# Summing edge messages by node: features by nodes, without a transpose, and one VectorE loop

## The diff under test

The tile sum swaps its operands: three slices of 128 of `prod` are loaded as weights, and `hot` is streamed, so `bank_c` holds features by nodes. The sums are then in the form that `fold` wants: ScalarE copies them from `bank_c` straight to `aggT`, and the transposes, `bank_t`, `agg` and a semaphore pair go; each window's output comes one window sooner. `carry` is changed in the same way. TensorE keeps the bank's number in a register, and the branch for a quad without a new window comes first. VectorE uses `spread_pair` in all 196 bodies, in one loop; `pair` goes.

```diff
 def tile_sum(n, j, q):
     freed = {(0, 1), (1, 1)}
-    op = nc.tensor.matmul(bank_c[:, bass.ds(q, 1), 0:FEAT].rearrange("p o f -> p (o f)"),
-                          hot[:, n, j, :], prod[:, n, j].rearrange("p c f -> p (c f)"),
-                          start=False, stop=True, skip_group_check=True)
+    for c in range(3):
+        op = sum_part(q, n, j, c, hot[:, n, j, :])
...
 def carry(n, j, k):
     take(pe, hotx_ready)
     q = pe.snap(k & 1).with_bounds(min_val=0, max_val=1)
-    nc.tensor.matmul(bank_c[:, bass.ds(q, 1), 0:FEAT].rearrange("p o f -> p (o f)"), hotx[:],
-                     prod[:, n, j].rearrange("p c f -> p (c f)"), start=True, stop=True,
-                     skip_group_check=True).then_inc(sums_done, 1)
+    pe.reg_mov(side, q)
+    sum_part(q, n, j, 0, hotx[:], True).then_inc(sums_done, 1)
+    sum_part(q, n, j, 1, hotx[:])
+    sum_part(q, n, j, 2, hotx[:]).then_inc(hotx_free, 1)
...
-def turn(free=None):
-    rows = agg[:].rearrange("p c f -> p (c f)")
-    for c in range(3):
-        op = nc.tensor.transpose(bank_t[:, P * c:P * (c + 1)], rows[:, P * c:P * (c + 1)], ident[:])
-        if c == 0 and free is not None:
-            op.then_inc(free, 1)
-    op.then_inc(aggT_mm, 1)
...
 def entered(k, n, j):
-    with pe.If(k > 2):
+    with pe.If(k > 1):
         take(pe, agg_copied)
         mix()
-        carry(n, j, k)
-        turn(hotx_free)
         pe.nop()
-    with pe.Else():
...
+    carry(n, j, k)
...
 def evacuate(q):                                       # ScalarE
     take(act, sums_done)
-    nc.scalar.copy(agg[:].rearrange("p c f -> p (c f)"),
+    nc.scalar.copy(aggT[:],
...
-    def transposed():                                  # ScalarE
-        take(act, aggT_mm)
-        return nc.scalar.copy(aggT[:], bank_t[:, 0:3 * P])
...
-quads(dve, 0, quad, between, spread_quad, last_rows_free)   # bodies 0..83 spread_pair, then pair
+quads(dve, 0, quad, between, freed)                         # spread_pair in all bodies
```

More of the change, by code:

```diff
@@ L32 @@
 BP = BT // 2
-EARLY = 84
 AHEAD = 4
@@ L76, in gnn_kernel @@
         bank_c = psum("bank_c", [P, 2, 512])
-        bank_t = psum("bank_t", [P, 512])
         bank_o = psum("bank_o", [P, 512])
@@ L111, in gnn_kernel @@
         hotx = sb("hotx", [P, P])
-        agg = sb("agg", [P, 4, MID])
         aggT = sb("aggT", [P, 3 * P])
@@ L214, in gnn_kernel @@
         agg_copied = sem("agg_copied")
-        aggT_mm = sem("aggT_mm")
-        aggT_ready = sem("aggT_ready")
         o_ready = sem("o_ready")
@@ L233, in passes, with quads @@
             return eng.value_load(row[0:1, 2 * QUADS:2 * QUADS + 1], min_val=1, max_val=NB)
-        def quads(eng, table, quad, between, early=None, turn=None):
+        def quads(eng, table, quad, between, done=None):
             reps = passes(eng)
@@ L249, in window @@
                 return eng.snap(win, min_val=0, max_val=NB - 1)
[L251 to L258, removed]
             with eng.Fori(0, reps) as rep:
@@ L264, in quads, with fetch @@
                     eng.nop()
[L265 to L271, removed]
+                eng.addr_align(BLOCK, max_nops=4)
+                with eng.Fori(0, BODIES) as g:
+                    for s in range(BQ):
+                        def fetch():
+                            eng.reg_load(words[(s + 1) % BQ],
+                                         row[0:1, bass.ds(g * BQ + (table * QUADS + s + 1), 1)])
+                        quad(s, g, eng.snap(words[s]), enter, window, fetch)
+                if done is not None:
+                    done()
         def field(eng, value, j):
@@ L521, in advance @@
                 q = act.snap(k & 1).with_bounds(min_val=0, max_val=1)
-                q1 = act.snap(1 - q).with_bounds(min_val=0, max_val=1)
                 with act.If(k > 1):
-                    with act.If(k > 2):
-                        transposed()
+                    evacuate(q)
+                    with act.If(k > 3):
+                        stored()
+                        store((k - 4).with_bounds(min_val=0, max_val=NB - 2), q, P)
                         act.nop()
[L527 to L535, removed]
+                    fetched()
+                    fetch_x((k - 2).with_bounds(min_val=0, max_val=NB - 2), q)
                     act.nop()
@@ L560, in _ @@
             act.drain().then_inc(b_free, 1)
-            for k in range(NB, NB + 5):
-                if k - 3 < NB:
-                    transposed().then_inc(aggT_ready, 1)
+            for k in range(NB, NB + 4):
                 if k - 2 < NB:
@@ L566, in _ @@
                 stored()
-                if k - 4 < NB:
+                if k - 3 < NB:
                     fetched()
-                store(k - 5, (k - 1) % 2, P if k - 5 < NB - 1 else LASTN)
-                if k - 3 < NB:
-                    fetch_x(k - 3, (k - 3) % 2)
+                store(k - 4, k % 2, P if k - 4 < NB - 1 else LASTN)
+                if k - 2 < NB:
+                    fetch_x(k - 2, k % 2)
             take(act, out_stored, 16)
@@ L732, in entered @@
                 carried(col, window)
-                with dve.If(k > 3):
-                    output((k - 4).with_bounds(min_val=0, max_val=NB - 1),
-                           dve.snap(k & 1).with_bounds(min_val=0, max_val=1))
+                with dve.If(k > 2):
+                    output((k - 3).with_bounds(min_val=0, max_val=NB - 1),
+                           dve.snap((k + 1) & 1).with_bounds(min_val=0, max_val=1))
                     dve.nop()
@@ L768, in spread_pair, with quad @@
                 make_hot_tile(ahead, 1, bass.ds(g * BT + (n * 2 + 3), 1)).then_inc(prod_ready, 1)
[L770 to L791, removed]
+            def quad(s, g, word, enter, window, fetch):
                 round_ = dve.snap(g * 16 + 16).with_bounds(min_val=16, max_val=16 * BODIES)
                 for h in range(2):
-                    one(s, h, g, round_)
+                    spread_pair(s, h, g, round_)
                     if h == 0:
@@ L814, in _, with freed @@
             make_hot(0, slice(0, 2))
[L815 to L821, removed]
+            def freed():
                 dve.drain().then_inc(g_free, 1)
-            quads(dve, 0, quad, between, spread_quad, last_rows_free)
-            for k in range(NB, NB + 4):
-                output(k - 4, k % 2)
+            quads(dve, 0, quad, between, freed)
+            for k in range(NB, NB + 3):
+                output(k - 3, (k - 3) % 2)
         @block.tensor
@@ L911, in _ @@
             pe.wait_ge(fold_done, 1)
+            side = pe.alloc_register("side")
+            pe.reg_mov(side, 0)
+            def sum_part(q, n, j, c, onto, fresh=False):
+                to = bank_c[:, bass.ds(q, 1), P * c:P * (c + 1)].rearrange("p o f -> p (o f)")
+                rows = prod[:, n, j].rearrange("p c f -> p (c f)")
+                return nc.tensor.matmul(to, rows[:, P * c:P * (c + 1)], onto, start=fresh and c == 0, stop=True,
+                                        skip_group_check=True)
             def carry(n, j, k):
@@ L915, in carry, with mix @@
                 q = pe.snap(k & 1).with_bounds(min_val=0, max_val=1)
-                nc.tensor.matmul(bank_c[:, bass.ds(q, 1), 0:FEAT].rearrange("p o f -> p (o f)"), hotx[:],
-                                 prod[:, n, j].rearrange("p c f -> p (c f)"), start=True, stop=True,
-                                 skip_group_check=True).then_inc(sums_done, 1)
-            def mix(first=None):
+                pe.reg_mov(side, q)
+                sum_part(q, n, j, 0, hotx[:], True).then_inc(sums_done, 1)
+                sum_part(q, n, j, 1, hotx[:])
+                sum_part(q, n, j, 2, hotx[:]).then_inc(hotx_free, 1)
+            def mix():
                 take(pe, o_free)
@@ L927, in mix @@
                     at += 2 * width
-                    if c == 0 and first is not None:
-                        op.then_inc(first, 1)
                 op.then_inc(o_ready, 1)
-            def turn(free=None):
-                rows = agg[:].rearrange("p c f -> p (c f)")
-                for c in range(3):
-                    op = nc.tensor.transpose(bank_t[:, P * c:P * (c + 1)], rows[:, P * c:P * (c + 1)], ident[:])
-                    if c == 0 and free is not None:
-                        op.then_inc(free, 1)
-                op.then_inc(aggT_mm, 1)
             def entered(k, n, j):
-                with pe.If(k > 2):
+                with pe.If(k > 1):
                     take(pe, agg_copied)
                     mix()
-                    carry(n, j, k)
-                    turn(hotx_free)
                     pe.nop()
-                with pe.Else():
[L949 to L958, removed]
+                carry(n, j, k)
             def tile_sum(n, j, q):
                 freed = {(0, 1), (1, 1)}
-                op = nc.tensor.matmul(bank_c[:, bass.ds(q, 1), 0:FEAT].rearrange("p o f -> p (o f)"),
```

(38 more changed lines are left out.)

## The program it belongs to

```
h  = max(layernorm(x), 0)
x1 = linear(h) * node_attr (+ the same with node_crystal_attr)     # [n, 160]
weight = silu(edge_length_embedded @ W_fc1) @ W_fc2                 # [E, 192]
gs, gv = x1s[edge_src], x1v[edge_src]
mid0a = w0 * gs * e_s                  # 64
mid0b = w3 * (gv . e_v) / sqrt(3)      # 32
mid1a = w1 * gs * e_v                  # 64 x 3
mid1b = w2 * gv * e_s                  # 32 x 3
agg = segment_sum(concat(mid0a, mid0b, mid1a, mid1b), edge_dst) / 4
out = x + C_S * sc(h) + C_X * l3(l2(agg))
```

## The kernel as it stood

| | |
|---|---|
| median time | 2208.17 us |
| profiled execution: own time / span | 2209.14 us / 2207.3 us |
| TensorE busy (matmul / weight load) | 2130.9 us, 97% / 1459.8 us, 66% |
| VectorE, ScalarE, GpSimd busy | 80%, 84%, 72% |
| gathers by GpSimd | 1568, 1568.9 us busy, 540.5 us idle ahead of them |
| DMA | 176.77 MB, mean 80 GB/s |
| granted TensorE clock, mean | 0.995 |

### Profiler output for the unedited kernel

The page is one execution under the profiler, slowest core; times in us unless marked ns, Lnnn a source line. Parts: engine busy times, 40 slices in busy tenths (PEclk is TensorE's granted clock), DMA queues, the critical chain, the costliest instruction groups (busy, mean ns, idle before and its releaser), DMA issues. The chain is left out here.

```text
span 2207.3 us, 65926 instructions
## 1 busy us (share of the span) xinstructions
PE 2130.9 (97%) x9843; PEld 1459.8 (66%) x9844; DVE 1765.0 (80%) x5847; ACT 1848.1 (84%) x7080; POOL 1578.7 (72%) x1595
## 2 busy tenths in 40 slices
PE   7989999999999999999999999999999999999998
PEld 7966666666666666666666666666666666666676
DVE  8948777778878888877788777878788888888887
ACT  5878888888888888888888888888888888888886
POOL 1057777777777777777777777777777777777774
PEclk9989999999999999999999999999999999999999
DMA  6523333233333333333333333333333333333333
GB/s 186 159 66 72 72 72 71 69 73 71 74 76 72 76 76 74 76 74 73 74 77 76 77 75 75 76 77 78 76 79 80 78 80 80 80 83 75 80 82 64
DMA packets 252615, 176.77 MB, mean 80 GB/s; under 512 B 147565, under 2 KB 223062, under 8 KB 252590
## 3 DMA queue, kind: packets, MB, share of 16 engines
q0 software_dynamic: 75792, 129.45, 24.0%
q1 hardware_dynamic: 147936, 30.87, 7.2%
q10 hardware_dynamic: 28862, 16.16, 2.6%
HBM read 160.24 MB, written 16.05 MB: 80 GB/s over the span
## 5 line engine op out<-in xcount | busy, mean ns | idle before, releaser
L411 POOL DMA_INDIRECT G<-x_table,idx x1568 | 1568.9, 1001 | 540.5 <-issue 317.7
L484 ACT ACTIVATE work<-bank_b,attr 128x96 f32<-128x96 f32 x6272 | 1510.8, 390 | 311.5 <-ACTq L226 295.8
L962 PE MATMUL bank_c<-work 128*128 128x384 f32 x3136 | 1186.8, 498 | 21.4 <-PEq L226 14.1
L962 PEld LDWEIGHTS bank_c<-work 128*128 128x128 f32 x3136 | 546.7, 189 | 334.2 <-issue 154.1
L882 PEld LDWEIGHTS bank_b<-wfc,hid 128*128 128x128 f32 x3148 | 540.8, 190 | 246.9 <-issue 114.2
L882 PE MATMUL bank_b<-wfc,hid 128*128 128x192 f32 x3148 | 650.1, 329 | 20.5 <-PEq L226 19.7
L782 DVE TENSOR_TENSOR work<-work,G 128x256 f32<-128x256 f32 x896 | 340.1, 421 | 0.0
L776 DVE TENSOR_TENSOR dot<-G,work 128x192 f32<-128x192 f32 x448 | 159.8, 357 | 170.3 <-DVEq L226 154.7
L459 ACT ACTIVATE hid<-bank_a 128x512 f32<-128x512 f32 x394 | 274.3, 697 | 0.0
L765 DVE TENSOR_TENSOR work<-work,G 128x256 f32<-128x256 f32 x672 | 253.2, 418 | 0.0
L754 DVE TENSOR_TENSOR dot<-G,work 128x192 f32<-128x192 f32 x336 | 120.2, 358 | 163.7 <-DVEq L226 162.7
(11 more groups left out here) (93 smaller groups left out, 860.0 us busy)
## 6 DMA issues: line engine op xcount, KB each, us to landing
G<-x_table,idx POOLq DMA_INDIRECT x1568
lens<-in_len_T SPq DMA_DIRECT2D x396, 20.0 KB
xw<-in_x ACTq DMA_DIRECT2D x98, 80.0 KB
out<-outs ACTq DMA_DIRECT2D x97, 80.0 KB
xin<-in_x SPq DMA_DIRECT2D x13, 560.0 KB, 5.5
x_table<-nodes SPq DMA_DIRECT2D x13, 560.0 KB, 3.3
idx<-in_src_q SPq DMA_DIRECT2D x396, 2.0 KB
attr<-in_attr_q SPq DMA_DIRECT2D x394, 8.0 KB
```

Of the source, the lines that this page charges most:

```text
L411: pool.indirect_dma_start(out=G[:, n, j, :], out_offset=None, in_=x1, in_offset=bass.IndirectOffsetOnAxis(ap=idx[:, s, h * 2 + j:h * 2 + j ...
L484: op = nc.scalar.activation(wts[:, r, j, c, :], bank_b[h][:, col:col + MID], ACT.Copy, scale=attr[:, s, 2 * h + j, c:c + 1])
L962: op = nc.tensor.matmul(bank_c[:, bass.ds(q, 1), 0:FEAT].rearrange("p o f -> p (o f)"), hot[:, n, j, :], prod[:, n, j].rearrange("p c f -> ...
```

## Timing with the edit

Slower: a run takes 0.91% more time than it did.

The changed kernel takes 2230.9 us (median of 20 runs, 2221.2 to 2244.57) beside 2209.72 us for the kernel before: 1.0091 of its time, 95% interval 1.0077 to 1.0104. It is slower by 0.9%, where 0.6% faster was forecast. The profiled execution has a span of 2224.0 us, 16.7 more than the one before.

The account below looks back on a forecast made before the run. The prediction took GpSimd's issue of gathers to bound the loop; 14 us less late waiting and a shorter tail, about 13 us in sum, gave 2195 us, 8 times in 10 between 2160 and 2240.

Parts of the forecast that it names:

- GpSimd's gathers bound the loop, TensorE's full row does not: Main loop: GpSimd's issue of gathers sets the pace, 1.27 us each between 220 and 600 us, 1.35 late.
- A tile's sum in six TensorE passes of 128 columns costs 0.11 us a pass, the weight load hidden: TensorE's tile sum: six short passes cost 0.66 us per tile, 0.02 more, 31 us of TensorE time over 1568 tiles.
- The strongest way to slower: TensorE's tile sum: passes 0.14 us apart, 0.84 us per tile, TensorE the limit late; about 2300 us.
- The transposes go, late waiting falls, the tail is shorter: 13 us gained: TensorE loses about 47 us of turns over 97 windows; 14 us of late gather waiting and a shorter tail give about 13.
- The one-hot rows in two pieces stay within VectorE's idle time: VectorE late in the loop: 18% idle, so one-hot rows in two pieces should stay within it.
- The longer gathers late were taken as a fixed length: GpSimd late in the loop: a gather takes 1.02 us, 0.06 of the 0.08 us more per gather being its length.
- back-pressure: GpSimd late in the loop: if the long gathers are themselves held back by slower engines, the time falls to about 2150 us.
- The range: Whole kernel: 2160 to 2240 us, 8 times in 10; within 2% 0.70, faster by over 2% 0.17, slower 0.13.

## Looking back

### Why the prediction was wrong

The main cause of the measured loss: gathers held by VectorE's products. GpSimd issues 1568 gathers one after another and sets the pace of the loop, and a gather whose start falls on the start of the two 256-element products of VectorE, with two SBUF inputs each, takes up to 1.58 us (1.30 in the mean) in place of 0.95. Such starts went from 116 to 220, and what their gathers took over 0.95 us from 39.2 to 76.8 us; all gathers together were busy for 1596.2 us where it was 1568.9, and the span grew by 16.7 us. With the second input taken from the products, the 50 gathers at the same place took 0.95 us in the mean, 4 gathers in place of 111 were over 1.3 us, and the changed kernel was 0.2% ahead of the kernel before with the same products (2175.02 and 2179.21 us).

- **GpSimd's gathers bound the loop, TensorE's full row does not.** Right, and it is why the change could lose with TensorE work that stayed nearly the same. TensorE shows 96% busy after, 97% before.
- **A tile's sum in six TensorE passes of 128 columns costs 0.11 us a pass, the weight load hidden.** Right: twelve in 1.50 us, 0.11 apart. The strongest way to slower, passes 0.14 us apart and TensorE as the limit, did not happen.
- **The transposes go, late waiting falls, the tail is shorter: 13 us gained.** (The terms, 14 us of waiting and a shorter tail, come to a little more than 13.) Right in direction, too large in size: the gaps between gathers shrank by 4.0 us and the tail by 5.8. With VectorE's two loops left as they were, the swap took 2200.11 us, 0.9981 of before (0.9964 to 0.9998): a gain of 4 us, a third of what was forecast.
- **The one-hot rows in two pieces stay within VectorE's idle time.** This step failed: it put VectorE's one loop at nothing, by VectorE's busy time (18% idle late) and not by what its instructions hold back. The one loop put alone into the kernel before took 2217.03 us, 1.0048 of before (1.0032 to 1.0065), with 14.4 us more waiting ahead of gathers and none more in the gathers themselves. Put on top of the swap it cost more, from 0.9981 to 1.0091 of before, and there by held gathers: these were busy for 1570.5 us with the swap alone and for 1596.2 us with both, while the waits went from 530.4 to 533.1 us only. Of these 25.7 us, 10.4 stand in the first 672 gathers, where the two kernels run the same instructions; so not all of it is shown to be the loop's.
- **The longer gathers late were taken as a fixed length.** This step failed too, and it is the main one. The prediction saw that a gather took 1.02 us late and 0.96 early, named back-pressure as the way in which this could fall, and had no term for gathers that grow, which came to 27.3 us, 16.7 of them in the first 672 gathers. The 0.06 us are a mean of gathers of 0.95 us and of held ones behind the entries of windows, up to 2.2 us long in the kernel before, and how many there are hangs on where VectorE's pair stands when GpSimd starts, which the change moves.
- **The range.** The measured 2230.9 us lies within 2160 to 2240 us, but for a reason that the forecast did not have: its way to a loss was TensorE, and the loss came by GpSimd and VectorE. That is luck.

What stays open: why swap and loop together bring 220 gathers to that place, when the swap alone brings 103 and the loop alone 105. It is not a sum of the parts. Nor is it the instructions alone: in the first 672 gathers, where the swap alone and the whole change run the same ones, 35 gathers started at that place with the swap alone and 94 with both. The trace shows that the two engines can fall into step: a held gather and its gap take 1.88 us, as does a VectorE pair that has work waiting, so the next gather meets the products again, and 25 times a gather over 1.3 us followed another. With VectorE's reduction put between the two products this ended: no two gathers over 1.3 us in a row, 1.0054 of before in place of 1.0091. In the unswapped sum with the one loop the same order lost time, 1.0108 in place of 1.0048, with gathers busy for 1579.5 us in place of 1568.1; the order is no cure in itself. That a shift of some hundredths of a microsecond behind each window's entry decides it is what the timelines suggest (a gather 0.03 us ahead of the products took 0.94 us); no run shifted it alone. Why the one loop makes gathers wait late was not tried either; in it a gather buffer is given back only behind the next pair's first product, which is a candidate.

The Trainium skill bears on this on the page SBUF — State Buffer, section "Who interferes with whom": a VectorE instruction with two SBUF inputs contends with a GpSimd instruction that reads SBUF, and a reduction on this chip does not contend.

### What to carry to other kernels

Where GpSimd's gathers set the pace, look at the spread of their lengths, not the mean, and set each start beside what VectorE runs at that moment; busy shares of TensorE and VectorE say nothing on it. Any change that moves VectorE's instructions can add or remove such collisions, so a change to another engine should be timed with and without them (here by products with one input) before it is judged: the changed kernel, 0.9% behind, came out 0.2% ahead. Two parts of a change need not add up: 0.2% faster and 0.5% slower made 0.9% slower together.

### What the runs showed of the hardware

- An indirect gather of 128 rows took 0.94 to 0.95 us with a 0.30 us gap, and up to 1.58 us when it started with two fp32 products of 256 elements and two SBUF inputs. The same gather beside reductions of as many elements, as long on VectorE (0.73 and 0.75 us for two), took 0.94 us. A comparison with two SBUF inputs that reads no gathered rows held a gather too (1.23 us).
- The products were not held by gathers: each took 0.40 to 0.47 us in the changed kernel.
- Six fp32 passes of 128 columns, each with a new 128x128 weight load, went at 0.11 us apart, a third of the 0.32 us of a pass of 384 columns: two tiles' sums took 1.50 us with twelve weight loads where they had taken 1.45 with four.
